# Attention by blocks of 128 queries with four heads at once, probabilities scaled ahead of their transposes

## The chip, the cores and the metric

The kernel runs on one core of a Trainium2 chip. The metric is the device time of one launch in microseconds (us). A core has five engines with a queue each: PE (TensorE, matmuls and transposes; PEld is its weight load), ACT (ScalarE), DVE (VectorE), POOL (GpSimd) and SP, which here only issues transfers. The engines meet at semaphores, and each works off its own list of instructions in order.

## What is computed

A transformer block in float32: `x = x + LN(attention(LN(x)))`, then `x = x + LN(ffn(LN(x)))`, where the second part is a mixture of 32 experts. The change is in the attention:

```python
# B, T, M = 4, 1024, 512 tokens; G = 4 groups of H = 4 query heads, D = 128
q = jnp.einsum('bim,ghmd->bghid', x, w_aq)      # rope on q and k
k = jnp.einsum('bim,gmd->bgid', x, w_ak)
v = jnp.einsum('bim,gmd->bgid', x, w_av)
s = jnp.einsum('bghid,bgjd->bghij', q * qk_mult, k * qk_mult)
s = s - 1e30 * mask                              # causal: i < j masked
p = jax.nn.softmax(s, axis=-1)
o = jnp.einsum('bghij,bgjd->bghid', p, v)
r = jnp.einsum('bghid,ghdm->bim', o, w_ao)
```

## The kernel before, in words

A product of two float32 matrices is made of three matmuls in the type fp32r (`mm3`, lines 886 to 888): high × high, high × low and low × high, where each operand was split into a high part (a copy that rounds) and a low part (the difference). So each matrix that PE writes and is to multiply again is read twice from PSUM: ACT copies the high part, then DVE subtracts to get the low part.

The loops run over 4 batches `b` and 4 groups `g`: 16 iterations. On PE and DVE the groups are unrolled inside a loop over batches; on ACT a loop over groups lies in one over batches. The order of the work on each engine is written out by hand. One iteration has these stages.

- **Projections.** `project(t)` for 8 tiles of 128 tokens: 4 chunks of a 512-wide and a 256-wide `mm3` (q for four heads; k and v), into the two slots of the PSUM tile `S` in turn. ACT copies the 768 columns out (line 769), DVE and POOL apply the rope (lines 575 to 586, 424, 425), PE transposes the result (lines 943, 946), ACT and DVE split it (lines 761, 566).
- **Score rows.** A row is 128 queries of one head against all keys up to them, 128 to 1024 wide: `scores` on PE into a slot of `S`, the negated maximum on DVE (line 598), the exponential with its sum on ACT (line 777), the reciprocal of the sum on DVE (line 604).
- **Units.** The work after that goes by 16 units of one head and 256 queries, in an order that mixes short and long ones (`UNITS`). For each pair of key tiles PE transposes the probabilities into one of two slots of `TP` (`transpose_pair`, line 986), ACT copies the high part `pth` (line 785), DVE makes the low part `ptl` (line 610), and `value_pair` multiplies by v. There are 40 such pairs in an iteration. At a unit's end `spread` transposes the two columns of reciprocals over a PSUM area (line 994, two transposes), ACT copies that (line 842), DVE multiplies (line 616), and POOL splits the product into `oTh` and `oTl` (lines 454, 456).
- **Output projection.** `project_out` for 8 query tiles, 4 heads × `mm3` of 512 columns each; DVE adds the result to `racc`. Four of the eight (`PROJECT_LAST`) are made among the first score rows of the next group, and for the last group of a batch directly behind it.
- **Beside it** run small pieces (`beside`): the normalization of two tiles of the next batch and of two tiles of the batch before, with some transposes and router logits on PE.

The lists of each engine and the functions called are in the code below.

Of the kernel before, what the change touches and what calls it, by code (L numbers as in the profile page):

```python
# [29 lines left out]
P = 128  # L30
# [33 lines left out]


X_STAT, X_NORM, X_TURN, X_LOW = {0: 0, 1: 1}, {1: 0, 3: 1}, {2: 0, 4: 1}, {3: 0, 5: 1}
R_STAT, R_NORM, R_ADD = {3: 0, 7: 1}, {5: 0, 8: 1}, {5: 0, 8: 1}
A_STAT, A_SCALE = {6: 0, 9: 1}, {7: 0, 10: 1}
H_NORM, H_TURN = {7: 0, 11: 1}, {8: 0, 14: 1}
LOGITS, TOP, KEEP = {10: 0, 15: 1}, {11: 0, 15: 1}, {13: 0, 16: 1}  # L70
EXTRA = {2: 1, 4: 2, 8: 3, 10: 4, 14: 5, 15: 6}
SIDE = 6
EARLY = [(u, 0) for u in range(len(UNITS) // 2 + 2, len(UNITS) - 2, 2)]
RELOAD = 8
# [6 lines left out]
def wait_apart(eng, sem, value):  # L81


    value = eng.to_reg(value)
    eng.wait_ge(sem, 1)
    eng.wait_ge(sem, value)
# [5 lines left out]

HALFU = len(UNITS) // 2


PROJECT_AT = {HALFU + n: [IB * BLOCKS[0][n] + a for a in range(IB)] for n in range(2)}
PROJECT_LAST = [IB * ib + a for ib in BLOCKS[1] for a in range(IB)]


OUTPUTS = [("r", t) for t in PROJECT_LAST]  # L100
OUTPUTS += [x for u in range(len(UNITS)) for x in [("r", t) for t in PROJECT_AT.get(u, [])] + [("o", u)]]
PROJECTED = [n for kind, n in OUTPUTS if kind == "r"]
FINAL = PROJECTED[len(PROJECT_LAST):] + PROJECT_LAST
# [15 lines left out]
def attention(nc, x, w_aq, w_ak, w_av, w_ao, norm_w, router_w, sg, su, sd, const, x2_d, h_d, r_d, xt_d, topi, coef, shared, wsh, wsl):  # L119
    with ExitStack() as ctx:  # L120
# [15 lines left out]
        prob = sb("prob", [P, 2, IB, T])  # L136
        pth, ptl = sb("pth", [P, 2, M], F32R), sb("ptl", [P, 2, M], F32R)
        oTh, oTl = sb("oTh", [P, 2, H, IB * P], F32R), sb("oTl", [P, 2, H, IB * P], F32R)
        racc = sb("racc", [P, NT, M])
        work = sb("work", [P, NT, M])  # L140
        lgt = sb("lgt", [P, 2, E])
# [11 lines left out]
        onorm = sb("onorm", [P, IB * P])  # L153
        negmax, rsum, rinv = sb("negmax", [P, 4]), sb("rsum", [P, 4]), sb("rinv", [P, 4])
# [9 lines left out]
        short = flat[:, 0:2 * IB * (T // 2)].rearrange("p (n a t) -> p n a t", n=2, a=IB)  # L164
        raw = [flat[:, i * PW:(i + 1) * PW] for i in range(2)]
        t1 = [flat[:, 2 * PW + i * RW:2 * PW + (i + 1) * RW] for i in range(2)]
        t2 = [flat[:, 2 * PW + (2 + i) * RW:2 * PW + (3 + i) * RW] for i in range(2)]
        slotA, slotB, slotC, slotD = (flat[:, 2048 + i * M:2048 + (i + 1) * M] for i in range(4))
# [7 lines left out]
        xin = prob[:].rearrange("p a b t -> p (a b t)").rearrange("p (t m) -> p t m", m=M)  # L176
# [4 lines left out]
        def probs(u, a):  # L181

            if u == 0:
                return prob[:, 1, a]
            return (short if UNITS[u][0] < NIB // 2 else prob[:])[:, u // 2 % 2, a]

        def bank(kind, n):

            return O[:, OUTPUTS.index((kind, n)) % 2]

        def slot(parts, u):

            ib, h = UNITS[u]
            return parts[:, ib // (NIB // 2), h]

# [15 lines left out]
        s_done = sem("s_done")  # L211
        s_read = sem("s_read")
# [5 lines left out]
        pv_done = sem("pv_done")  # L218
        o_hi = sem("o_hi")
        o_split = sem("o_split")  # L220
        o_free = sem("o_free")
        r_done = sem("r_done")


# [2048 lines left out]
```

## Time and profile before

| | us |
|---|---|
| median of 3 runs (3603.1 to 3612.1) | 3607.4 |
| span of the profiled execution | 3595.0 |
| PE busy in it | 3377.7 |
| DVE busy | 2172.0 |
| POOL busy | 1725.4 |
| ACT busy | 1618.2 |

The profile is one execution. Its span runs from the first to the last instruction; the time of the profiled execution as a whole was not recorded, and the median lies 12.4 us above the span. The attention takes the span's first 2425 us, the experts the rest. A busy matmul counts with its whole way through the array, so matmuls that follow each other overlap; how fast they go is read from the starts of two that follow each other in the timeline.

### The profile page before, as it was taken

The page shows a single profiled execution, that of the slowest core. Times are in us where ns is not written, and L with a number is a line of the kernel's source. Part 1 is how long each engine was busy: PE and PEld are TensorE (multiplying, and loading weights), DVE is VectorE, ACT ScalarE, POOL GpSimd, SP SyncE. Part 2 cuts the span into 40 slices and gives each one's busy share as a digit, 9 for nine tenths or more (in the row PEclk, how much of TensorE's full clock was granted, in tenths as well). Part 3 has the DMA queues.
Part 4 walks back from the last instruction along what each step waited for, and adds up shares of the span by engine and source line. Part 5 has one row for each costly group of instructions (what it writes and reads, how often), then busy time and mean ns, then how long its engine had stood idle before and what let it go on. Part 6 is the DMA issues. An engine that isn't in the chain of part 4 may idle for free. (4 is left out here: it accounts for less than half of the span.)

```text
span 3595.0 us, 74355 instructions
## 1 busy us (share of the span) xinstructions
PE 3377.7 (94%) x20374; PEld 2897.4 (81%) x20375; DVE 2172.0 (60%) x4752; ACT 1618.2 (45%) x3639; POOL 1725.4 (48%) x2228
## 2 busy tenths in 40 slices
PE   6999999999999999999999999985898999999987
PEld 5888888888888888888878888874687878788766
DVE  6666665666666566666656666656764454454448
ACT  2544545445454354544535445443122555555544
POOL 2645435444354353644536445354522555555548
PEclk9999999999999999999999999996899999999999
DMA  2211103111021220210312102026333888888877
GB/s 78 75 33 39 60 19 113 58 39 60 19 66 42 78 83 21 64 43 29 111 42 63 44 28 68 22 83 230 109 106 90 185 204 179 195 187 185 188 174 267
DMA packets 232290, 339.46 MB, mean 94 GB/s; under 512 B 20848, under 2 KB 106096, under 8 KB 231184
## 3 DMA queue, kind: packets, MB, share of 16 engines
q1 hardware_dynamic: 198672, 244.43, 21.2%
q0 software_dynamic: 33280, 91.02, 12.8%
q8 instruction: 152, 2.49, 0.3%
q14 instruction: 186, 1.52, 0.1%
HBM read 225.00 MB, written 110.38 MB: 93 GB/s over the span
## 5 line engine op out<-in xcount | busy, mean ns | idle before, releaser
L610 DVE TENSOR_TENSOR ptl<-TP,pth 128x512 fp32r<-128x512 f32 (+1 forms) x640 | 407.5, 637 | 268.1 <-ACT pth L785 257.8
L785 ACT CAST pth<-TP 128x512 fp32r<-128x512 f32 (+1 forms) x640 | 346.9, 549 | 332.8 <-PE TP L986 329.2
L886 PE MATMUL O<-pth,vh 128*128 128x256 f32 (+1 forms) x1280 | 402.1, 314 | 27.2 <-DVE ptl L610 24.1
L598 DVE TENSOR_REDUCE negmax<-S 128x1 f32<-128x384 f32 (+7 forms) x512 | 379.6, 747 | 32.6 <-PE S L971 27.1
L888 PE MATMUL O<-pth,vl 128*128 128x256 f32 (+1 forms) x1280 | 359.1, 281 | 0.0
L887 PE MATMUL O<-ptl,vh 128*128 128x256 f32 (+1 forms) x1280 | 358.8, 280 | 0.0
L886 PE MATMUL S<-wph,shared 128*128 128x512 f32 (+1 forms) x1024 | 353.6, 345 | 1.7 <-DVE shared L551 1.7
L887 PE MATMUL S<-wpl,shared 128*128 128x512 f32 (+1 forms) x1024 | 346.2, 338 | 0.0
L888 PE MATMUL S<-wph,shared 128*128 128x512 f32 (+1 forms) x1024 | 345.0, 337 | 0.0
L777 ACT ACTIVATE prob<-S,negmax 128x768 f32<-128x768 f32 (+5 forms) x288 | 266.1, 924 | 138.9 <-DVE negmax L598 138.9
L424 POOL TENSOR_TENSOR work<-work,cst 128x320 f32<-128x320 f32 x128 | 133.1, 1040 | 407.1 <-ACT work L769 407.1
L1724 POOL DMA_INDIRECT acc_d<-yb,idy x144 | 229.4, 1593 | 200.6 <-ACT yb L1775 184.3
L886 PE MATMUL S<-kTh,shared 128*128 128x512 f32 (+3 forms) x768 | 300.5, 391 | 25.7 <-ACT work L777 9.0
L769 ACT COPY work<-S 128x768 f32<-128x768 f32 x128 | 102.6, 801 | 416.8 <-PE S L888 229.8
L886 PEld LDWEIGHTS O<-pth,vh 128*128 128x128 f32 x1280 | 244.7, 191 | 54.5 <-DVE ptl L610 32.0
L454 POOL TENSOR_SCALAR oTh<-onorm 128x256 fp32r<-128x256 f32 x256 | 104.2, 407 | 354.6 <-DVE onorm L616 354.1
L986 PE MATMUL TP<-cst,prob 128*128 128x128 f32 x1776 | 270.5, 273 | 0.0
L888 PE MATMUL S<-kTh,qTl 128*128 128x512 f32 (+3 forms) x768 | 265.9, 346 | 0.0
L887 PE MATMUL S<-kTl,shared 128*128 128x512 f32 (+3 forms) x768 | 264.7, 345 | 0.0
L887 PEld LDWEIGHTS O<-ptl,vh 128*128 128x128 f32 x1280 | 243.1, 190 | 0.0
L1102 PE MATMUL S<-weh,hTh 128*128 (+1 forms) x576 | 240.2, 417 | 2.2 <-DVE wel L1816 2.2
L888 PEld LDWEIGHTS O<-pth,vl 128*128 128x128 f32 x1280 | 241.8, 189 | 0.0
(319 smaller groups left out, 9318.0 us busy)
## 6 DMA issues: line engine op xcount, KB each, us to landing
raww<-in_L_ffn_w_dram SPq DMA_DIRECT2D x95, 512.0 KB, 9.3
stage<-in_L_attn_w_aq_dram SPq DMA_DIRECT2D x68, 256.0 KB, 2.8
stage<-in_L_attn_w_ao_dram SPq DMA_DIRECT2D x64, 256.0 KB, 2.6
work<-in_L_attn_x_dram SPq DMA_DIRECT2D x64, 256.0 KB, 2.8
xt_d<-work SPq DMA_DIRECT2D x64, 256.0 KB, 2.9
a<-acc_d SPq DMA_DIRECT2D x64, 256.0 KB, 4.1
shared<-xt_d POOLq DMA_DIRECT2D x6, 2048.0 KB, 11.3
h_d<-work SPq DMA_DIRECT2D x40, 256.0 KB, 3.0
```

The costliest lines, as they stand in the source:

```text
L424: nc.gpsimd.tensor_tensor(dst[:, :, 0, :], src[:, :, 1, :], tab, ALU.mult)
L454: nc.gpsimd.tensor_scalar(slot(oTh, u), onorm[:], 1.0, 1.0, ALU.mult, ALU.mult).then_inc(o_hi, 1)
L598: nc.vector.tensor_reduce(negmax[:, n % 4:n % 4 + 1], S[:, a, 0:(IB * ib + a + 1) * P], AX_X, ALU.max, negate=True).then_inc(max_ready, 1)
L610: nc.vector.tensor_tensor(ptl[:, n % 2, 0:w], TP[:, n % 2, 0:w], pth[:, n % 2, 0:w].bitcast(F32), ALU.subtract).then_inc(tp_lo, 1)
L777: nc.scalar.activation(probs(u, a)[:, 0:w], S[:, a, 0:w], ACT.Exp, bias=negmax[:, n % 4:n % 4 + 1], accum_out=rsum[:, n % 4:n % 4 + 1]).th ...
L785: nc.scalar.copy(pth[:, n % 2, 0:w], TP[:, n % 2, 0:w]).then_inc(tp_hi, 1)
L886: mm(out, ah, bh, start=first, stop=False)
L887: mm(out, ah, bl, start=False, stop=False)
L888: return mm(out, al, bh, start=False, stop=last)
L986: ins = nc.tensor.transpose(TP[:, n % 2, m * P:(m + 1) * P], probs(u, a)[:, j * P:(j + 1) * P], ident)
L1102: nc.tensor.matmul(out, ah, bh, start=first, stop=False)
L1724: nc.gpsimd.indirect_dma_start(acc_d[s], bass.IndirectOffsetOnAxis(ap=idy[:, s:s + 1], axis=0), yb[:, s], None, compute_op=ALU.add).then_i ...
```

## The change

The units are replaced by 36 steps (`STEPS`): a step is one tile of 128 queries `u`, one key tile `j ≤ u`, and all four heads, so one `mm3` of 512 columns. The query tiles go in rising order. The score rows go in the same order, four heads of a tile behind each other; the table `ROWS_AT` says beside which step a row is made, `RESULT_AT` says where a tile's output projection is made.

```diff
+STEPS = [(u, j) for u in range(NT) for j in range(u + 1)]
+FILLS = [("p", t) for t in range(NT - 1)] + [("s", k) for k in range(H - 1)] + [("p", NT - 1)] + [("s", k) for k in range(H - 1, NROW)]
+ROWS_AT = {(0, 0): (10, 11), (1, 0): (12, 13), (1, 1): (14,), (2, 0): (15,), (2, 1): (16,), (3, 0): (17,), (3, 1): (18,), (3, 2): (19,)}
+ROWS_AT.update({(u, j): (H * (u + 1) + j,) for u in range(4, NT - 1) for j in range(H)})
+RESULT_AT = {(1, 1): 0, (2, 1): 1, (3, 2): 2, (4, 3): 3, (5, 4): 4, (6, 3): 5}
...
+                def scale(k):
+                    wait_apart(pool, rinv_ready, it * NROW + k + 1)
+                    p = probs(k // H, k % H)
+                    nc.gpsimd.tensor_scalar(p, p, rinv[:, k % 8:k % 8 + 1], 1.0, ALU.mult, ALU.mult).then_inc(scaled, 1)
...
+                def rope_start(t):
+                    v.wait_ge(s_read, it * SG + (FILL_OF[("p", t)] + 1))
+                    nc.vector.tensor_tensor(vl[:, t], S[:, t % 2, RW:PW], vh[:, t].bitcast(F32), ALU.subtract)
...
+            def turn_step(it, n):
+                u, j = STEPS[n]
+                if j == 0:
+                    pe.wait_ge(scaled, it * NROW + H * (u + 1))
...
+            def value(it, n):
+                u, j = STEPS[n]
+                pe.wait_ge(tp_lo, it * TG + (NT + 2 * NT + n + 1 + 2))
...
+                mm3(O[:, u % 2], vh[:, j], vl[:, j], pth[:, n % 2], ptl[:, n % 2], j == 0, j == u).then_inc(pv_done, 1)
...
+                    for j in range(NT):
+                        if j + 1 < NT:
+                            turn_step(before, late + j + 1)
+                        project(j // MC, j % MC)
+                        value(before, late + j)
+                        if j == 3:
+                            out_project(before, NT - 2)
```

- **Scaling.** POOL multiplies each row of probabilities in SBUF by its reciprocal (`scale`), 32 instructions of 128 to 1024 columns in an iteration, and the first transposes of a query tile wait for its four rows. `spread`, ACT's copy of it, DVE's product and POOL's two split instructions per unit are gone. In their place ACT copies the finished output tile to `oTh` (`hi_out`) and DVE subtracts (`lo_out`), 8 times each, 512 wide.
- **Rope.** ACT copies v by itself and 640 columns; DVE reads the cosine product's and v's operand from PSUM. A slot of `S` that held a projection is therefore free when both ACT and DVE have read it (`s_read` and `p_read`).
- **Order.** The last projection is cut into its four chunks, and the first three score rows, all in slot 0, lie between them. The last query tile's 8 steps lie between the 8 chunks of the next group's first two projections, and so over the edge between two iterations. This goes over the edge of a batch too.
- **Loops.** The first four iterations are written out, on ACT the first one; PE and DVE then loop over three batches, ACT over fifteen iterations.
- **Room.** Small tiles get a buffer `slots` of their own, and `negmax`, `rsum` and `rinv` eight columns.

Three places as the built programs have them. The first is PE between the last projection (`wph` × tokens into `S`) and the first score rows (`kTh` × queries into `S`). Before, with transposes of a rope tile (`TP<-cst,work`) around the first row:

```order
L943 MATMUL TP<-cst,work 128x128 [waits tp_lo]
L943 MATMUL TP<-cst,work 128x128 x3
L945 REGISTER_ALU
L946 MATMUL TP<-cst,work 128x128 [waits tp_lo]
L962 REGISTER_ALU [waits tp_lo]
L886 MATMUL S<-kTh,shared 128x384 [waits s_read]
L887 MATMUL S<-kTl,shared 128x384
L888 MATMUL S<-kTh,qTl 128x384
L971 MATMUL S<-mskb,idb 128x128
```

Now, from the last matmul of the projection's second chunk:

```order
L1027 MATMUL S<-wph,shared 128x256
L1025 MATMUL S<-kTh,shared 128x128 [waits s_read]
L1026 MATMUL S<-kTl,shared 128x128
L1027 MATMUL S<-kTh,qTl 128x128
L1124 MATMUL S<-mskb,idb 128x128
L1025 MATMUL S<-wph,shared 128x512
L1026 MATMUL S<-wpl,shared 128x512
L1027 MATMUL S<-wph,shared 128x512
L1025 MATMUL S<-wph,shared 128x256
L1026 MATMUL S<-wpl,shared 128x256
L1027 MATMUL S<-wph,shared 128x256
L1025 MATMUL S<-kTh,shared 128x128 [waits s_read]
```

What moved: a projection's chunk now stands between two score rows that use the same slot, and each row waits for `s_read` of the one before it.

The second is a unit's or step's product with v on PE. Before, the end of a short unit (`O<-pth,vh`), the two transposes of reciprocals and the next pair's transposes:

```order
L886 MATMUL O<-pth,vh 128x256 [waits tp_lo]
L887 MATMUL O<-ptl,vh 128x256
L888 MATMUL O<-pth,vl 128x256
L886 MATMUL O<-pth,vh 128x128
L887 MATMUL O<-ptl,vh 128x128
L888 MATMUL O<-pth,vl 128x128
L991 ISA
L994 MATMUL O<-cst,rinv 128x128 [waits rinv_ready]
L994 MATMUL O<-cst,rinv 128x128
L986 MATMUL TP<-cst,prob 128x128 [waits tp_lo]
L986 MATMUL TP<-cst,prob 128x128 x3
```

Now, the step (1, 0) with the transposes of the next step behind it, which are the first of query tile 2:

```order
L1025 MATMUL O<-pth,vh 128x512 [waits r_free,tp_lo]
L1026 MATMUL O<-ptl,vh 128x512
L1027 MATMUL O<-pth,vl 128x512
L1050 MATMUL TP<-cst,work 128x128 [waits tp_lo,scaled]
L1050 MATMUL TP<-cst,work 128x128 x3
L1025 MATMUL S<-kTh,shared 128x512 [waits s_read]
```

What moved: six matmuls became three of 512 columns, the pair behind them is gone, and the transposes wait for `scaled`.

The third is DVE around step (4, 3), where the last row of query tile 5 is made (L676 is the row's maximum, L684 a reciprocal, L604 the low part of the transposed probabilities, L615 or L617 takes an output projection's result). Only now:

```order
L604 TENSOR_TENSOR ptl<-TP,pth 128x512 [waits tp_hi]
L684 RECIPROCAL rinv<-rsum 128x1 [waits scaled,s_read]
L676 TENSOR_REDUCE negmax<-S 128x1 [waits s_done]
L615 COPY racc<-O 128x512 [waits r_done]
L684 RECIPROCAL rinv<-rsum 128x1 [waits scaled,s_read]
L604 TENSOR_TENSOR ptl<-TP,pth 128x512 [waits tp_hi]
L609 TENSOR_TENSOR oTl<-O,oTh 128x512 [waits o_hi]
```

What stands there: the reciprocal of the row whose maximum is just above comes behind the copy of an output projection's result, which waits for `r_done`.

## Rows read from the trace of the kernel before

**Rows 1.** The page: the span and TensorE's busy time

```profile
span 3595.0 us, 74355 instructions
...
PE 3377.7 (94%) x20374; PEld 2897.4 (81%) x20375; DVE 2172.0 (60%) x4752; ACT 1618.2 (45%) x3639; POOL 1725.4 (48%) x2228
```

**Rows 2.** Busy time by stretch: the attention, and one group's iteration in it

```profile
core 0: us, PE busy (x) PEld busy (x) DVE busy (x) ACT busy (x) POOL busy (x), PEclk, DMA share, GB/s
...
90.00:2425.00 2335.00, 2261.03 (x14939) 1983.41 (x14937) 1474.81 (x3175) 1093.26 (x2572) 1104.19 (x1666) 1.00 0.17 54
...
328.00:474.30 146.30, 143.71 (x953) 126.25 (x952) 93.99 (x202) 69.08 (x164) 69.45 (x104) 1.00 0.14 44
```

**Rows 3.** Timeline of ScalarE: the first instruction of three iterations (start, duration)

```profile
474.28 1.28 ACT L769 ACT_TABLE_LOAD   x1 [2.63 <-issue]
...
620.93 1.28 ACT L769 ACT_TABLE_LOAD   x1 [2.95 <-issue]
...
775.26 1.28 ACT L769 ACT_TABLE_LOAD   x1 [2.45 <-issue]
```

**Rows 4.** Timeline at the end of a batch's last group

```profile
614.35 0.49 PE L986 MATMUL TP<-cst,prob 128*128 128x128 f32 x3
...
614.80 0.28 PE L887 MATMUL O<-ptl,vh 128*128 128x256 f32 x1
...
614.92 0.28 PE L888 MATMUL O<-pth,vl 128*128 128x256 f32 x1
...
614.95 0.48 ACT L785 CAST pth<-TP 128x384 fp32r<-128x384 f32 x1 [1.35 <-PE TP L986]
...
615.47 0.56 DVE L610 TENSOR_TENSOR ptl<-TP,pth 128x384 fp32r<-128x384 f32 x1 [1.14 <-ACT pth L785]
...
616.08 0.39 PE L886 MATMUL O<-pth,vh 128*128 128x256 f32 x1 [0.53 <-DVE ptl L610]
...
616.54 0.22 PE L886 MATMUL O<-pth,vh 128*128 128x128 f32 x1
...
616.82 0.40 PE L994 MATMUL O<-cst,rinv 128*128 128x128 f32 x2
...
619.67 0.63 PE L886 MATMUL O<-woh,oTh 128*128 128x512 f32 x1 [2.45 <-POOL oTl L456]
...
620.11 0.63 PE L887 MATMUL O<-wol,oTh 128*128 128x512 f32 x1
...
626.40 0.39 PE L887 MATMUL O<-wol,oTh 128*128 128x512 f32 x1
...
626.63 0.39 PE L888 MATMUL O<-woh,oTl 128*128 128x512 f32 x1
```

**Rows 5.** VectorE's costliest groups in the attention, by shape

```profile
L610 DVE TENSOR_TENSOR ptl<-TP,pth 128x512 fp32r<-128x512 f32 x382 | 264.1, 691 | 177.1 <-ACT pth L785 166.9
...
L575 DVE TENSOR_TENSOR work<-work,cst 128x640 f32<-128x640 f32 x120 | 135.8, 1132 | 75.3 <-ACT work L769 75.3
...
L585 DVE TENSOR_TENSOR work<-work 128x320 f32<-128x320 f32 x120 | 58.0, 483 | 0.6 <-issue 0.6
...
L604 DVE RECIPROCAL rinv<-rsum 128x1 f32<-128x1 f32 x508 | 54.4, 149 | 0.0
...
L598 DVE TENSOR_REDUCE negmax<-S 128x1 f32<-128x128 f32 x64 | 17.5, 274 | 0.0
```

**Rows 6.** ScalarE's groups in the attention, by shape

```profile
L785 ACT CAST pth<-TP 128x512 fp32r<-128x512 f32 x382 | 225.6, 591 | 253.6 <-PE TP L986 253.2
...
L769 ACT COPY work<-S 128x768 f32<-128x768 f32 x120 | 96.2, 801 | 387.9 <-PE S L888 214.2 <-DVE work L586 173.5
...
L777 ACT ACTIVATE work<-S,negmax 128x128 f32<-128x128 f32 x64 | 23.6, 368 | 77.0 <-DVE negmax L598 77.0
```

**Rows 7.** GpSimd's groups in the attention, by shape

```profile
L424 POOL TENSOR_TENSOR work<-work,cst 128x320 f32<-128x320 f32 x120 | 124.8, 1040 | 369.8 <-ACT work L769 369.8
...
L454 POOL TENSOR_SCALAR oTh<-onorm 128x256 fp32r<-128x256 f32 x256 | 104.2, 407 | 354.6 <-DVE onorm L616 354.1
```

More of the change, by code:

```diff
@@ L90, in flatten @@
     return t[:].rearrange("p c n -> p (c n)")
[L93 to L103, printed above, removed]
+FINAL = list(range(NT))
 CHUNKS = [("c", 0), ("c", 1), ("x", 0), ("x", 1), ("x", 2), ("x", 3), ("c", 0), ("x", 4), ("c", 1), ("x", 5), ("x", 6), ("x", 7)]
@@ L179, in attention, with probs @@
         sin = cst[:, C_SIN:C_SIN + NT * HALF].rearrange("p (t c) -> p t c", t=NT)
[L181 to L194, printed above, removed]
+        place = {0: 0, 1: 512, 3: 1536, 5: 1024, 7: 0, 2: 0, 4: 1536, 6: 0}
+        def probs(u, h):
+            at, w = place[u] + h * (u + 1) * P, (u + 1) * P
+            return (prob if u in (0, 1, 3, 5, 7) else flat)[:, at:at + w]
         def chunk(k):
@@ L696, in _, with lo_step, lo_out @@
-            with v.Fori(0, B) as b:
-                for g in range(G):
-                    iteration(b, g, {0: "middle", 1: "last"}.get(g, ""))
+            def lo_step(it, n):
+                v.wait_ge(tp_hi, it * TG + (NT + 2 * NT + n + 1))
+                nc.vector.tensor_tensor(ptl[:, n % 2], TP[:, n % 2], pth[:, n % 2].bitcast(F32), ALU.subtract).then_inc(tp_lo, 1)
+            def lo_out(it, u):
+                v.wait_ge(o_hi, it * NT + u + 1)
+                nc.vector.tensor_tensor(oTl[:, u % 2], O[:, u % 2], oTh[:, u % 2].bitcast(F32), ALU.subtract).then_inc(o_split, 1)
@@ new lines, in _ @@
+            for g in range(G):
+                iteration(g, g - 1 if g else None, 0, g)
+            with v.Fori(1, B) as b:
+                for g in range(G):
+                    it = v.snap(b * G + g)
+                    iteration(it, v.snap(it - 1), b, g)
+            end = N - 1
+            for n in range(NSTEP - NT + 1, NSTEP):
+                lo_step(end, n)
+                if n == NSTEP - NT + 2:
+                    top(end, 1)
+                if n == NSTEP - NT + 4:
+                    add_result(end, NT - 2, False)
@@ L847, in _ @@
+            iteration(0, None)
+            with act.Fori(1, N) as i:
+                it = act.snap(i)
+                iteration(it, act.snap(it - 1))
+            end = N - 1
+            for n in range(NSTEP - NT + 1, NSTEP):
+                hi_step(end, n)
+                if n == NSTEP - NT + 3:
+                    keep(end, (2 * end + NTILE - NT) % NTILE, 1)
+            hi_out(end, NT - 1)
             act.wait_ge(x2_out, 16 + 32 * B * G)
@@ L1076, in _ @@
-                    if g == G - 1:
-                        behind, mb = pe.snap(it + 1), pe.snap(m0 + MG)
-                        for t in PROJECT_LAST:
-                            project_out(t, behind, mb)
+                    iteration(it, pe.snap(it - 1), b, g)
+            end = N - 1
+            for n in range(NSTEP - NT, NSTEP):
+                if n + 1 < NSTEP:
+                    turn_step(end, n + 1)
+                value(end, n)
+                if n == NSTEP - NT + 3:
+                    out_project(end, NT - 2)
```

1033 lines of the change are left out of this document (542 added, 491 removed).

## Prediction

> **What bounds the kernel now.** I read the page first, for the engine that is never long idle: PE is busy 3377.7 of 3595.0 us [rows 1]. The windows then say where: in the attention PE is busy 2261 of 2335 us, and in one iteration 143.7 of 146.3, so it waits 2.6 us there, while DVE is at 94, POOL and ACT at 69 [rows 2]. ScalarE's first instructions give the length of an iteration: 146.7 us from 474.3 to 620.9, but 154.3 to the next one, since a batch ends there [rows 3]. That makes a mean of (3 × 146.65 + 154.3) / 4 = 148.6. In the timeline I read how fast matmuls follow each other: 512 columns every 0.23 us (0.231 over longer stretches), 256 every 0.12 (0.118), a triple of 128 columns in 0.28, the two reciprocal transposes 0.12 each, a transpose 0.11 [rows 4]. So PE's pace is that of its columns, and only work that is taken off it, or waits that are put on it, move the time. The experts behind the attention aren't touched.
>
> Added up at these spacings, an iteration's matmuls take: projections 96 × (0.231 + 0.118) = 33.5, output projections 96 × 0.231 = 22.2, probability transposes 144 × 0.109 = 15.7, rope transposes 3.9, rows (72 matmuls of 512 columns, 24 each of 384, 256 and 128, and the masks) 27.2, products with v 27.2, reciprocal transposes 32 × 0.12 = 3.9, side work 3.5: 137.1 us. The 9.2 that are left of 146.3 are 2.6 of waits and 6.6 at some 166 places where a matmul comes behind a wait, 0.04 each. A place where PE really stood costs more: the matmul after the wait of 0.53 us needs 0.22 to its neighbour in place of 0.12 [rows 4], so 0.1.
>
> **The change, part by part** (per iteration).
>
> *Taken off PE.* The 32 reciprocal transposes: −3.9. The products: 64 × 3 × 0.118 + 16 × 0.284 = 27.2 now, 36 × 3 × 0.231 = 24.9 after: −2.3. The columns are the same, so the halved count of matmuls gains only this. Places with waits fall from 166 to 134: −1.3. The end of a batch has no special form any more: −7.7 in one iteration of four, −1.9 in the mean.
>
> *ACT, DVE, POOL.* The output tile costs the same columns as before on ACT and DVE. The cosine product, 1.13 us with both operands in SBUF (L575), is nearer L610, one operand in PSUM, 0.69 for 512 columns: 0.83 for 640. POOL loses 16 × (0.41 + about 0.7) and gets 32 scalings of 0.3 to 1.05 us (from L454, 0.41 for 256 columns, and about 0.08 more per 100): about +4 us on 69 [rows 5 to 7]. None becomes the bound by its sum.
>
> *Waits put on PE: the short rows.* I walk the four queues from the end of the seventh projection (time 0) to the end of step (1, 1). Durations: maximum 0.27 for 128 columns, exponential 0.37 and 0.2 for its sum, copy of 640 columns about 0.7 (between L785 and L769), `pth` 0.59, `ptl` 0.69, rope's sums 0.48 twice, its crossed products 0.9 twice on POOL, reciprocal 0.15, and 0.03 to 0.1 per hop [rows 4 to 7].
> The row 0 waits for both readers of the slot: ACT until 1.1, DVE's v and cosine product until 2.15. PE is there at 1.04: 1.1 lost. Row 2 waits for row 1's maximum, which on DVE lies behind a tile's `qTl` (ready 5.0) and `kTl`, then for its exponential until 6.55; PE is there at 5.7: 0.9. Row 4 waits for row 3's exponential behind the copy of the last projection: 0.5. Row 6: row 4's maximum lies behind the rope's cosine product and `qTl` on DVE: 0.9. Row 8: row 6's maximum behind the rope's sums: 0.9. The first step's transposes wait for a `kTl` and `qTl` that waited for them: 0.8. Row 12: 0.6. Step (2, 0)'s transposes wait for `scaled`: ACT works off the copy of a side tile (0.8), `oTh`, `pth` before DVE gets to the reciprocals of rows 10 and 11, and POOL scales two rows of 384: 1.9. In all 7.6 us of waits, and 27 restarts at 0.1: 10.3 where the matmuls take 20.0. PE ends step (1, 1) at 30.3.
>
> *Waits further on.* The maximum of a tile's last row is followed on DVE by the result of an output projection (the third place in the order), 2.8 us of PE. The reciprocal comes 3.7 us after the row, POOL's scaling ends at 4.7, PE is at the next tile's transposes after 2.8 + 0.74 = 3.5: 1.2 lost, for tile 4 and for tile 5; tiles 6 and 7 have steps between. A step without a row takes PE 0.49 + 0.74, and the way from transposes over ACT and DVE to the product is 0.6 + 0.59 + 0.69 and hops = 2.05 (1.73 where 384 columns go, 614.35 to 616.08 [rows 4]), against 1.7 of work: 0.35 at some three places, 1.0. POOL's last two weight splits follow row 31's scaling and end 0.6 after PE wants the new weights. ACT's jump back, 2.45 to 2.95 us [rows 3], now falls between two steps: the table load of 1.28 us stands only once in the new program, and PE's cover leaves 0.5. Together 4.5. The other 107 places at 0.04: 4.3.
>
> So an iteration is 137.1 − 3.9 − 2.3 = 130.9 of matmuls, 10.3, 4.5 and 4.3: 150.0, against 148.6: +1.4, and 16 times that +22 us. If none of the new waits appeared, it would be 130.9 + 5.4 = 136.3 or −197 us; the other bound is below.
>
> *The jumps of PE.* Before, output projections lay ahead of PE's jump in its queue and covered it. Now one `mm3` of 0.7 us does. No row shows an uncovered jump of PE: its bounds are nothing and ScalarE's 2.95 [rows 3] plus what a halved clock costs. The granted clock drops to 1.2 GHz after the wait of 2.45 us at 619.67: matmuls of 512 columns then start every 0.44 instead of 0.23, about 1.6 us in all over eight of them [rows 4]. I take 2 jumps of 2.5 and 1.6 and 2 for the entry: +10, and 0 to 15 as the range.
>
> **Sum:** 22 + 10 = 32 us, on the median 3607: 3640 us. The sum is one of differences, so the 12 us between span and median stay as they are.
>
> **A rule weighed.** The row shows 1.13 us for the cosine product of 640 columns, more than 2 × 0.48 for the two sums of 320 [rows 5], and it runs while POOL makes its crossed products. The Trainium skill (SBUF — State Buffer, Who interferes with whom) says that GpSimd and a VectorE instruction with two inputs in SBUF exclude each other for a whole instruction. By it the rope's sums, two SBUF inputs, now meet scalings and splits that POOL didn't have there. In rows: one of the eight, tile 7's, is on PE's path, and a POOL instruction of 0.4 (L454) to 1.04 us (L424) ahead of it costs that much: 16 × 0.4 to 1.0 = 6 to 17 us. It could make the forecast 3646 to 3657. The same rule speaks for the cosine product's new operand in PSUM, which I had from L610 already.
>
> **Rivals.**
> - *Most of the short rows' waits don't appear, and it gets faster.* If the four engines overlap better than my walk (a hop less in each round, DVE's instructions ending in each other's shadow), half of the 12 us of waits go: −6 × 16 = −96, +32: 3545; with a third gone 3575. It decides at 2 us of 12. For it: before, PE waits only 2.6 us in an iteration, with the same kinds of chain. Against: those chains had 11 us of output projections and long rows between them. Chance 0.31; I put it at 3565.
> - *The clock.* PE works 20 of 30 us around the short rows. If it drops to 1.2 GHz there each time, as after the 2.45 us wait, 16 × 1.6 to 3.2 = 26 to 51 us come on top: 3665 to 3690. For it: the waits of 1.1 and 1.9 us. Against: the only wait in these rows that a drop follows is 2.45 us long, and none here is. Chance 0.12.
> - *It evens out.* Gains of 9.4 and new waits just balance, 3597 to 3618. Chance 0.14.
>
> **How the numbers follow.** The forecast, 3640 with its own range 3618 to 3665, has 0.43. Slower by over 0.3% is that and the clock's case: 0.54. Within 0.3% (11 us, about what a measurement of this kernel tells from no change): 0.14. Faster: 0.32. The range 3545 to 3700 takes in the rivals but for 0.2: the far side of the first (3500 and less) and a clock low for longer.
>
> **What would show it.** The L994 group is gone, products with v are 1728 matmuls of 512 columns that start 0.23 us apart. PE's idle time in a regular iteration is 10 to 14 us, not 2.6. The list of waits shows PE waiting at the first score rows for ACT's exponentials and DVE's p_read, and at transposes for POOL's scaling, some 2 us for query tile 2 and about 1.2 for tiles 4 and 5. The last tile's steps have no wait over 0.6. Iterations are all of one length, near 150 us, but the ones with a jump of PE. If PE's idle time stays under 8 us, the walk is wrong and the time is below 3600. If POOL is busy over 80 us in an iteration, its scaling costs more than L454 says, and all tiles wait for it.

## The result and the profile after

The changed kernel takes 3935.44 us (median of 4 runs, 3929.81 to 3940.3) where the kernel before, on the same chip, takes 3605.24: a ratio of 1.0912, 95% interval 1.0894 to 1.0929. The forecast was 3640, its range ended at 3700. The direction was right; the loss is ten times the one forecast.

The page of the kernel after (its span, and busy time by engine), against [rows 1]:

```profile
span 3928.0 us, 67193 instructions
PE 3432.2 (87%) x17749; PEld 2818.0 (72%) x17751; DVE 2140.6 (54%) x4432; ACT 1620.4 (41%) x3560; POOL 1808.0 (46%) x2228
```

The same stretch by stretch: the attention, and one group's iteration, against [rows 2] (columns: stretch, its length, busy us and instructions of PE, PEld, DVE, ACT and POOL, granted clock, DMA share, GB/s):

```profile
60.00:2700.00 2640.00, 2299.74 (x12277) 1891.83 (x12276) 1438.07 (x2851) 1087.56 (x2475) 1170.78 (x1638) 0.94 0.15 46
925.70:1095.20 169.50, 147.75 (x790) 121.06 (x788) 92.11 (x182) 69.49 (x158) 74.59 (x105) 0.94 0.13 38
```

This iteration is 23.2 us longer, 169.5 against 146.3; from one first score row to the next the others take 167 to 174 us, where they took 140 to 163. Three things make the 23.2 up. PE is idle for 21.75 us and not 2.6: +19.1. The granted clock is 0.94, so 0.06 × 169.5 = 10.2 us are added to the matmuls. What is left, 147.75 − 10.2 = 137.5 of busy time against 143.7, is 6.2 less, which is the 3.9 + 2.3 that the forecast took off. DVE, ACT and POOL are busy for 92, 69 and 75 us of 169: none of them is near its limit. So the time went into waits and the clock, not into work. Over 16 iterations that is +306, +163 and −99; with the batch ends' longer form gone (−31) it comes to about 340.

The whole loss lies in the attention. The mask's product in each score row, before and after (first and last start us):

```profile
L971 PE MATMUL S<-mskb,idb x512: 229/230/234, 75.4 to 2389.8; 128*128 128x128 bf16 x171
```

```profile
L1124 PE MATMUL S<-mskb,idb x512: 228/230/331, 77.2 to 2722.2; 128*128 128x128 bf16 x171
```

From the first to the last it is 2314 us before and 2645 after: 331 more, as much as the whole program has.

PE's waits over the whole program (engine, tile and line, what it waited for: total us, times, longest):

```profile
PE TP L1050 <- POOL work L429: 114.0, 48, 3.1
PE S L1025 <- DVE work L663: 64.3, 16, 4.1
PE TP L1050 <- POOL prob L429: 54.4, 32, 3.3
PE S L1025 <- ACT prob L911: 33.7, 50, 1.0
...
PE O L1142 <- DVE racc L617: 22.1, 12, 1.9
PE S L1025 <- POOL wpl L361: 15.9, 13, 1.3
...
PE TP L1050 <- issue: 6.8, 2, 3.4
```

And the waits of one iteration in order of time (the bracket at the end is what PE waited before the row's matmul):

```profile
919.47 0.48 PE L1025 MATMUL S<-kTh,shared 128*128 128x128 f32 x1 [4.05 <-DVE work L663]
...
928.79 0.39 PE L1025 MATMUL S<-kTh,shared 128*128 128x256 f32 x1 [0.44 <-ACT prob L911]
931.27 0.39 PE L1025 MATMUL S<-kTh,shared 128*128 128x256 f32 x1 [0.65 <-ACT prob L911]
933.39 0.44 PE L1025 MATMUL S<-kTh,shared 128*128 128x384 f32 x1 [0.95 <-ACT prob L911]
936.11 1.09 PE L1050 MATMUL TP<-cst,prob 128*128 128x128 f32 x8 [0.70 <-DVE qTl L653]
...
944.94 0.66 PE L1050 MATMUL TP<-cst,work 128*128 128x128 f32 x4 [1.84 <-POOL work L429]
...
971.69 0.66 PE L1050 MATMUL TP<-cst,work 128*128 128x128 f32 x4 [2.31 <-POOL work L429]
...
989.31 0.66 PE L1050 MATMUL TP<-cst,prob 128*128 128x128 f32 x4 [2.72 <-POOL prob L429]
...
1010.07 0.66 PE L1050 MATMUL TP<-cst,work 128*128 128x128 f32 x4 [3.05 <-POOL work L429]
...
1031.06 0.66 PE L1142 MATMUL O<-cst,slots 128*128 128x128 f32 x4 [1.77 <-DVE racc L617]
```

They read like this. Among the short rows, rows 4, 6 and 8 wait 0.44, 0.65 and 0.95 us and the first step's transposes 0.70, where the walk of the four queues had 0.5, 0.9, 0.9 and 0.8; row 2's 0.9 is missing (it waits 0.7 us in two of the sixteen iterations). Tile 2's transposes wait 1.84 (forecast 1.9). But the first score row waits 4.05 (forecast 1.1), tiles 4 and 5 wait 2.31 and 2.72 (forecast 1.2 each), tile 6 waits 3.05 and the turn of the norm-2 block 1.77, where the forecast had none.

Now the clock. Stretches around waits of that list:

```profile
935.00:937.00 2.00, 1.30 (x12) 1.01 (x11) 1.43 (x4) 1.32 (x5) 1.76 (x3) 1.00 0.00 0
...
943.00:945.00 2.00, 0.16 (x2) 0.06 (x2) 2.00 (x6) 0.74 (x3) 1.14 (x2) 1.00 0.00 0
945.00:947.00 2.00, 2.00 (x9) 1.44 (x10) 1.54 (x6) 1.29 (x4) 0.81 (x3) 0.68 0.00 0
947.00:949.00 2.00, 2.00 (x6) 1.52 (x6) 0.61 (x2) 0.78 (x2) 1.52 (x3) 0.50 0.00 0
949.00:951.00 2.00, 2.00 (x10) 1.65 (x9) 0.20 (x1) 0.00 (x0) 0.00 (x0) 0.96 0.00 0
...
923.00:925.00 2.00, 2.00 (x9) 1.84 (x8) 0.95 (x3) 0.75 (x2) 0.00 (x0) 0.50 0.00 0
...
1031.00:1033.00 2.00, 1.89 (x12) 1.47 (x12) 0.76 (x3) 1.65 (x5) 0.00 (x0) 1.00 0.00 0
```

The clock column is 1.00 behind waits of 0.95 and 0.70. It falls to 0.50, the 1.2 GHz level, after the wait of 1.84 us, and stays there for some 3 us of work; after the 4.05 us it is still there at 925. But it is 1.00 right behind the wait of 1.77 us that ends at 1031.06, so length alone does not decide. Counted over the attention (a drop counts when it begins between the start of the wait and 2.5 us after its end), the clock fell behind all 15 waits of 3.9 us and more at the first score row, all 16 of 3.0 at tile 6, 14 of 16 of 2.6 to 3.3 at tile 5, 11 of 16 of 2.1 to 2.3 at tile 4, 10 of 16 of 1.8 at tile 2, and none of 15 of 1.6 to 1.9 at the norm-2 block's turn. To add it up over the attention I take windows of 10 us and twice (1 − clock) of each: 341 us at 1.2 GHz after, 7 before. Work that takes 341 us there takes half of that at 2.4 GHz, so about 170 of the 330 us are the clock's. (In some 20 of the 341 us PE stands idle, and idle time is not stretched: about 160 is nearer.) The same sum is given for each kernel below ("at half clock"; the column has two digits, so it is good to some 10 us).

### The profile page after: what moved, and what is told of

Its sections match the earlier page's. It is cut to its first block and busy times, and to the rows that moved or that the text cites. A ratio compares the mean times of both kernels' runs of the same rounds, so it can differ in the third digit from the quotient of the medians.

```text
span 3928.0 us, 67193 instructions
## 1 busy us (share of the span) xinstructions
PE 3432.2 (87%) x17749; PEld 2818.0 (72%) x17751; DVE 2140.6 (54%) x4432; ACT 1620.4 (41%) x3560; POOL 1808.0 (46%) x2228
## 3 DMA queue, kind: packets, MB, share of 16 engines
q14 instruction: 131, 1.07, 0.1%
## 5 line engine op out<-in xcount | busy, mean ns | idle before, releaser
L604 DVE TENSOR_TENSOR ptl<-TP,pth 128x512 fp32r<-128x512 f32 x576 | 396.8, 689 | 657.6 <-ACT pth L840 657.4
L840 ACT CAST pth<-TP 128x512 fp32r<-128x512 f32 x576 | 334.3, 583 | 365.0 <-PE TP L1050 362.3
L429 POOL TENSOR_SCALAR prob<-prob,rinv 128x128 f32<-128x128 f32 (+4 forms) x320 | 235.7, 739 | 523.6 <-DVE rinv L684 523.6
L676 DVE TENSOR_REDUCE negmax<-S 128x1 f32<-128x896 f32 (+7 forms) x512 | 377.2, 745 | 93.8 <-PE S L1124 93.6
L911 ACT ACTIVATE prob<-S,negmax 128x128 f32<-128x128 f32 (+4 forms) x320 | 226.3, 709 | 475.4 <-DVE negmax L676 475.4
L1025 PE MATMUL S<-kTh,shared 128*128 128x512 f32 (+3 forms) x768 | 322.8, 420 | 110.0 <-DVE work L663 64.3
L1025 PE MATMUL S<-wph,shared 128*128 128x512 f32 (+1 forms) x1024 | 378.4, 370 | 17.3 <-POOL wpl L361 15.9
L429 POOL TENSOR_SCALAR work<-work,rinv 128x384 f32<-128x384 f32 (+2 forms) x192 | 153.2, 800 | 391.5 <-DVE rinv L684 391.5
L1025 PE MATMUL O<-pth,vh 128*128 128x512 f32 x576 | 270.8, 470 | 6.0 <-DVE ptl L604 5.1
L1050 PE MATMUL TP<-cst,prob 128*128 128x128 f32 x1344 | 211.3, 284 | 72.1 <-POOL prob L429 54.4
L1025 PEld LDWEIGHTS S<-kTh,shared 128*128 128x128 f32 x768 | 159.1, 207 | 145.7 <-DVE work L663 51.0
L1050 PE MATMUL TP<-cst,work 128*128 128x128 f32 x960 | 163.3, 298 | 114.0 <-POOL work L429 114.0
L1050 PEld LDWEIGHTS TP<-cst,prob 128*128 128x128 f32 x1344 | 170.3, 146 | 127.7 <-POOL prob L429 71.6
```

The lines of the kernel that those rows point to most:

```text
L429: nc.gpsimd.tensor_scalar(p, p, rinv[:, k % 8:k % 8 + 1], 1.0, ALU.mult, ALU.mult).then_inc(scaled, 1)
L604: nc.vector.tensor_tensor(ptl[:, n % 2], TP[:, n % 2], pth[:, n % 2].bitcast(F32), ALU.subtract).then_inc(tp_lo, 1)
L676: nc.vector.tensor_reduce(negmax[:, k % 8:k % 8 + 1], S[:, slot_of(("s", k)), 0:(k // H + 1) * P], AX_X, ALU.max, negate=True).then_inc(ma ...
L840: nc.scalar.copy(pth[:, n % 2], TP[:, n % 2]).then_inc(tp_hi, 1)
L911: nc.scalar.activation(probs(u, k % H), S[:, slot_of(("s", k)), 0:w], ACT.Exp, bias=negmax[:, k % 8:k % 8 + 1], accum_out=rsum[:, k % 8:k ...
L1025: mm(out, ah, bh, start=first, stop=False)
```

## The experiments

All ratios are against the kernel before, run on the same chip in between. Its medians beside these runs lie between 3602 and 3605 us, so a difference of a few us between two runs says nothing.

**e_fill: is it the clock?**

```diff
+if j == 0 and u in (2, 4, 5, 6):          # turn_step, ahead of the wait for `scaled`
+    for _ in range(10): mm(TP[:, n % 2], vh[:, 0], woh[:, 0], start=True, stop=True)
...
 project(NT - 1, 0)
+pe.wait_ge(r_free, it * NT + 2)
+for _ in range(16): mm(O[:, 0], wph[:, 0, 0:P], wph[:, 0, 0:QW], start=True, stop=True)
 scores(0)
```

> This run leaves the changed kernel's work as it is and adds matmuls without a use on PE at the places where it waits: 16 of 512 columns (3.7 us at full clock) ahead of the first score row, where it waits 4.05 us, and 10 (2.3 us) ahead of the first transposes of query tiles 2, 4, 5 and 6, where it waits 1.8 to 3.1 us. Theory 'the clock': a good part of the 330 us is that the granted clock falls behind each of these waits; with PE kept at work it stays up (mean granted clock of an iteration from 0.94 to above 0.98) and the time falls by 60 to 130 us, to 3805 to 3875. Theory 'waits alone': the clock costs nothing that a wait doesn't cover, so the time stays at 3935 or rises by up to 30 where a filler overshoots its wait.

Measured 3802.33, ratio 1.0561 (1.0543 to 1.0578): 133 us less, with more work. That is just past the range's gain. At half clock it is for 48 us, not 341; half of those 293 is 147. So some 40 to 45% of the loss is the clock's, and that is shown and not argued. Why it is not the whole 147 is in the trace: between the first and the last score row PE's busy time at half clock falls from 326 to 47 us, which is worth 139. PE's idle time there falls from 339 to 149 us, by 190. Its whole busy time is 2306 us before the edit and 2370 with it, so the useless matmuls take 64 + 139, some 204 us: 14 more than they save in idle time. The stretch is 126 us shorter (2645 to 2519), which is 139 − 14.

**e_rowmax: the long tiles' ring.** In `iteration` on DVE, for query tiles 4 to 6:

```diff
+early = u >= 4 and j < H
+if early:
+    for k in ROWS_AT[(u, j)]: row_max(k)
 if j < u:
     lo_step(it, n + 1)
 for k in behind:
     recip(k)
...
 for k in behind:
-    row_max(k)
+    if not early: row_max(k)
```

> One edit to the changed kernel, on VectorE alone: in query tiles 4 to 6 a row's maximum is taken ahead of the low part of the next step's probabilities, not behind it. Theory 'a ring': in these steps each row's maximum waits for a low part, that for ScalarE's high part, that for the exponential of the row before, and that for its maximum, so a step takes the ring's sum (about 3.4 us in tile 5) and not PE's 2.5; with the ring open the waits ahead of the first transposes of tiles 5 and 6 and the one at the side transposes (2.7, 3.1 and 1.8 us) fall by half or more: 6 us an iteration and 2 to 4 us of clock, 130 to 160 us in all, 3775 to 3805. Rival, my forecast's reading: the lag comes from the reciprocal behind the output projection's result and from POOL's scaling alone; then the run stays within 30 us of 3935.

Measured 3725.67, ratio 1.0342 (1.0325 to 1.0359): 210 us less, more than the 130 to 160 expected and the largest single cause. What it undoes is seen in the kernel after, steps with a row of 896 columns each:

```profile
1003.08 1.01 ACT L911 ACTIVATE work<-S,negmax 128x896 f32<-128x896 f32 x1 [1.82 <-DVE negmax L676]
...
1004.08 0.58 ACT L840 CAST pth<-TP 128x512 fp32r<-128x512 f32 x1
...
1004.69 0.69 DVE L604 TENSOR_TENSOR ptl<-TP,pth 128x512 fp32r<-128x512 f32 x1 [1.64 <-ACT pth L840]
1005.30 0.15 DVE L684 RECIPROCAL rinv<-rsum 128x1 f32<-128x1 f32 x1
1005.37 1.07 DVE L676 TENSOR_REDUCE negmax<-S 128x1 f32<-128x896 f32 x1
...
1006.47 1.01 ACT L911 ACTIVATE work<-S,negmax 128x896 f32<-128x896 f32 x1 [1.82 <-DVE negmax L676]
```

From exponential to exponential it is 3.39 us, and each member waits for the one ahead: the exponential (1.01, and 0.19 for its sum) holds `pth` back on ACT, `pth` (0.58) releases `ptl` (0.69), which stands ahead of the row maximum on DVE (0.15 and 1.07), which releases the next exponential. Neighbours overlap by some 0.1 us, so from start to start it is 1.00 + 0.61 + 0.68 + 1.10 = 3.39. PE's work in a step is some 2.4 us. PE itself isn't in the ring, it runs ahead by the buffers that it has, and is then stopped by `scaled` of the tile's last row. With the maximum ahead of the low part:

```profile
1086.16 1.09 DVE L681 TENSOR_REDUCE negmax<-S 128x1 f32<-128x896 f32 x1 [0.78 <-PE S L1134]
...
1088.63 1.09 DVE L681 TENSOR_REDUCE negmax<-S 128x1 f32<-128x896 f32 x1 [0.71 <-PE S L1134]
```

A step takes 2.47 us, DVE waits for PE again, and in the list of waits the 114.0 and 54.4 us at the transposes become these, while the wait of 22.1 at the norm-2 block's turn is gone:

```profile
PE TP L1060 <- POOL work L434: 67.4, 45, 2.3
...
PE TP L1060 <- POOL prob L434: 26.2, 32, 1.2
```

At half clock 160 us instead of 341. So of the 210 us, 90 are the clock's and 97 are these three rows of waits.

What is left at the first transposes of tiles 4 and 5, in the same run:

```profile
1063.92 0.55 PE L1060 MATMUL TP<-cst,work 128*128 128x128 f32 x3 [2.31 <-POOL work L434]
...
1080.12 0.66 PE L1060 MATMUL TP<-cst,prob 128*128 128x128 f32 x4 [1.25 <-POOL prob L434]
```

Tile 5's wait has fallen from 2.72 to 1.25, and tile 6's is gone. Tile 4's is 2.31 as before: its rows are made beside the steps of tiles 2 and 3, where this edit changes nothing.

**e_cross: the first score row.** GpSimd's order:

```diff
-x_scale(0)
 cross(5)
-split_out(3)
-x_scale(1)
+x_scale(0)
 cross(6)
+x_scale(1)
+split_out(3)
```

> One edit to the changed kernel, on POOL alone: the scalings of the two side tiles come behind the crossed products of tiles 5 and 6 and the last split of the output weights behind tile 6's. Theory 'the lock': VectorE's two rope sums (0.48 us each by themselves, 0.82 and 1.55 beside a split) and the crossed products that wait behind them make the cosine product of tile 6 late, and PE waits 4.05 us at the first score row; with tile 6's products not behind a side scaling that waits for VectorE the wait falls to 1 to 2 us: 2 to 3 us and 1 us of clock an iteration, 50 to 65 us in all, 3870 to 3885. Rival: tile 6's cosine product is late for VectorE's own load; then the wait stays at 4 us and the time within 15 us of 3935.

Measured 3880.70, ratio 1.0777 (1.0756 to 1.0799): 55 us less, as expected. The first row's wait is 2.2 and not 4.05 us (35.6 us in all against 64.3), at half clock 285. Why it was 4.05, in the kernel after:

```profile
914.50 0.82 DVE L671 TENSOR_TENSOR work<-work 128x320 f32<-128x320 f32 x1 [1.57 <-POOL work L412]
...
915.07 1.38 POOL L361 TENSOR_TENSOR wol<-stage,woh 128x512 fp32r<-128x512 f32 x1
915.25 1.55 DVE L672 TENSOR_TENSOR work<-work 128x320 f32<-128x320 f32 x1
916.72 0.68 DVE L627 BATCH_NORM_STATS2 stx<-slots 128x6 f32<-128x512 f32 x1
...
917.60 0.69 DVE L653 TENSOR_TENSOR qTl<-TP,shared 128x512 fp32r<-128x512 f32 x1
...
918.61 0.81 DVE L663 TENSOR_TENSOR work<-S,cst 128x640 f32<-128x640 f32 x1
```

The rope's second sum takes 1.55 us instead of 0.48, exactly while GpSimd's split of a weight (L361) runs, and everything behind it on DVE, down to the cosine product (L663) that frees PE's slot, is late by that. And `cross(5)` itself stood behind `x_scale(0)` on GpSimd, whose statistics come from behind the rope on DVE. In e_cross that tile's two sums take 0.49 and 0.48 us. The edit changes both at once, the split beside the sums and the place of `cross(5)`, so how the 55 us are shared between them is open. The 2.2 us that remain are still twice the 1.1 of the forecast.

**e_late: two splits later still.** `split_out(2)` and `split_out(3)` behind the last crossed product.

> As e_cross, and two of the four splits of the output weights (each 0.6 and 1.3 us) are behind the last crossed product, so that no rope sum of tiles 4 to 7 runs beside a split. Theory 'the lock': VectorE's second rope sum is back near 0.48 us in these tiles, and the wait at the first score row falls to the 1.1 us of my walk: 70 to 90 us less than the changed kernel, 3845 to 3865. Rival: the splits behind make the first output projection wait for its weights, up to 2 us an iteration; then the gain is under e_cross's.

Measured 3904.62, ratio 1.0835 (1.0815 to 1.0855): 24 us more than e_cross: the rival. The first row's wait stays 35.0, and this row grows from 41.4 (longest 1.0) in e_cross:

```profile
PE S L1027 <- ACT prob L913: 58.3, 61, 2.3
```

The expected gain didn't come, and the rival's number came for another reason than its own. The edit does not do what it was made for: `split_out(2)`, now behind `scale(3)`, lies beside the rope's sums of tile 7.

```profile
1089.77 1.56 DVE L674 TENSOR_TENSOR work<-work 128x320 f32<-128x320 f32 x1
```

In e_cross this sum takes 0.49. Row 8, which waits for the exponential of a row whose maximum stands behind that sum on DVE, waits 2.03 us and more in all sixteen iterations instead of 0.96. Tile 4's two sums, which are back at 0.49 and 0.48, gave nothing: the first row's wait did not move.

**e_recip: the forecast's own mechanism for tiles 4 and 5.** The reciprocal of a tile's last row ahead of the output projection's sum on DVE:

```diff
+if (u, j) in ((3, 2), (4, 3), (6, 3)):
+    for k in behind: recip(k)
+    behind = ()
 if (u, j) in RESULT_AT:
```

> One edit to the changed kernel, on VectorE alone: at steps (3, 2), (4, 3) and (6, 3) the reciprocal of the row just made is taken ahead of the output projection's result, not behind it. My forecast gave 1.2 us to each of query tiles 4 and 5 for that order. If so, their waits (2.3 and 2.7 us) fall by about 1.2 each and with the clock the time by 40 to 60 us, to 3875 to 3895. Rival, the ring of row maximum, exponential and high part sets the lag of tiles 5 and 6: then only tile 4 gains, and the time falls by 15 to 30 us.

Measured 3940.09, ratio 1.0938 (1.0918 to 1.0958): nothing gained, neither the 40 to 60 us nor the rival's 15 to 30. The waits at the transposes stay (114.3 and 49.8), the one at the turn of the norm-2 block grows to 40.7 from 22.1. The wait for the next group's weights (`wpl`, 15.9), whose splits stand behind row 31's scaling, is gone, and what it gave is lost at that turn. Behind the ring the reciprocal's place does not count.

**f_three: the three together** (e_rowmax, e_recip, e_cross).

> The edits of e_rowmax, e_recip and e_cross together. If the three are separate causes, the gains add: 210 + 55 us and e_recip's, less some clock that they share: 3640 to 3670. Rival: they take each other's gain (the same wait shortened from several sides): not below 3700.

Measured 3634.51, ratio 1.0088 (1.0070 to 1.0106): 301 of the 330 us are given back by order alone, a little more than expected, at half clock 105. e_rowmax and e_cross add up to 265; 36 come on top. The waits say what they are. Tile 5's, 26.2 us in e_rowmax's list, is now this:

```profile
PE TP L1064 <- POOL prob L434: 2.8, 16, 0.2
```

And the 15.9 us for `wpl` are gone. That is 39 us of waits, at the two places where the reciprocal of a tile's last row was moved, (4, 3) and (6, 3). So once the ring is gone the reciprocal's place counts, at tile 5 by the 1.2 us per iteration of the forecast (no run had e_rowmax and e_recip alone). Tile 4's wait stays 2.31.

**f_all: the maximum first at every step from tile 1 on.**

> As f_three, and the maximum of a row stands ahead of the low part at every step with a row from query tile 1 on, not only in tiles 4 to 6. Theory 'a ring': tile 4's rows, made at tiles 2 and 3, run in the ring too, and its wait of 2.3 us and tile 2's of 1.8 us fall: 20 to 40 us less than f_three. Rival: in short tiles the product with v then waits for its low part, and nothing is gained or up to 15 us lost.

Measured 3673.52, ratio 1.0195 (1.0176 to 1.0215): 39 more than f_three, where the theory had 20 to 40 less and the rival up to 15 more. Tile 2's wait, in f_three and then in f_all:

```profile
1149.82 0.66 PE L1064 MATMUL TP<-cst,work 128*128 128x128 f32 x4 [1.83 <-POOL work L434]
```

```profile
1168.06 0.66 PE L1064 MATMUL TP<-cst,work 128*128 128x128 f32 x4 [3.04 <-POOL work L434]
```

The low part and the reciprocals come one maximum later there, and the wait for the scalings grows by 1.2 us, 19 of the 39 in 16 iterations; half clock is 143 us against 105, another 19. What breaks the ring in the long tiles costs in the short ones.

**f_move: f_all, with the last tile's output projection moved ahead of the first score row and the splits behind.**

> As f_all, and the last query tile's output projection (2.8 us of PE) stands behind the last projection's first chunk, just ahead of the first score row, where PE waits; the four splits of the output weights follow behind it. Theory 'cover': the wait at the first score row (1.9 us in e_cross, 4.05 in the changed kernel) is gone and with it a drop of the clock: 35 to 60 us less than f_all. Rival: the splits on POOL now delay the scalings of query tiles 1 and 2 or the first output projection, which takes more than the cover gives.

Measured 3657.08, ratio 1.0149 (1.0131 to 1.0167): 16 less than f_all, under half of the 35 to 60 expected. The first row's wait is covered, but waits for ACT's exponentials grow to 73.8 us.

**g_fill: f_three with useless matmuls in its waits** (8 ahead of the first score row, 4 ahead of tiles 2 and 4).

> f_three, whose three reorderings are kept, plus matmuls without a use where TensorE still waits in it: eight 512-column ones ahead of the first score row (1.8 us into a wait of 2.2), four ahead of the transposes of tile 2 (0.9 into 1.84) and of tile 4 (0.9 into 2.31). They save no work and no wait ends earlier. f_three had 99 us at half clock in the attention. Theory (half of what is left over the kernel before is the clock's): the stretch at half clock falls to under 40 us and the time by 25 to 45 us, to 3590 to 3610, which is level with the kernel before. Rival (the waits themselves cost all that is left, the clock nothing): 3625 to 3640.

Measured 3604.73, ratio 1.0002 (0.9993 to 1.0012), level with the kernel before, as expected. At half clock 10 us instead of 105; 30 us less, where half of 95 would be 47. As in e_fill the rest is overshoot: PE's idle time falls by 48 us, from 166 to 118, and the useless matmuls take some 62 (busy time 2188 and 2202, of it 105 and 10 at half clock).

**g_two: f_three with two more moves.**

```diff
-if (u, j) in ((3, 1), (5, 3)):            # DVE
+if (u, j) in ((3, 3), (5, 3)):
     h_stat(it, (u - 3) // 2)
 exp(0)                                    # ACT
+x_norm(it, 1)
 hi_tile(NT - 3)
...
-if (u, j) == (0, 0):
-    x_norm(it, 1)
```

> f_three plus two more moves inside the same order. VectorE takes the statistics of the first norm-2 block at step (3,3) and not at (3,1), where they waited for GpSimd's r_add and held the row maximum of row 19 back; ScalarE writes x_norm(1) behind the first exponential and not behind rows 10 and 11, where it stood ahead of the high part of tile 2's first step. Theory: the waits of 2.31 us ahead of tile 4 and of 1.84 us ahead of tile 2 go, 16 times 4.1 = 66 us at most, and 10 to 30 us of clock come with them: 3540 to 3590, faster than the kernel before. Rival: behind each stands the next member of the same chain (exponential, reciprocal, scaling, transposes in a row of hand-overs), so that half of each wait stays: 3590 to 3615.

Measured 3596.24, ratio 0.9981 (0.9968 to 0.9994): the rival's size. Tile 2 still waits 1.1 and tile 4 1.3 us (39.2 in all; 65.9 in f_three). About one of tile 4's 2.31 us is gone; of the two moves it is the statistics ahead of row 19's maximum that lie on its path, but neither was run alone. At half clock 54.

**g_move: g_two with the output projection moved.**

> g_two, with the output projection of the last query tile moved from behind the third projection block to just ahead of the first score row (1.3 us of matmuls lie there then), its sum on VectorE behind the projections' turns, and GpSimd's four splits of the weights behind the crossed products. Theory: the first score row's wait of 2.2 us goes, 20 to 35 us less than g_two with its clock. Rival: the splits, now late, hold the projections' last quarter or the scalings of tile 1 instead, as in e_late: within 10 us of g_two or above it.

Measured 3594.67, ratio 0.9984 (0.9974 to 0.9994), its rival. The 35.4 us of the first row are gone, at half clock it is for 84 us and not 54, and this has grown from 42.3:

```profile
PE S L1036 <- ACT prob L923: 73.5, 50, 2.5
```

**h_best: g_two with g_fill's matmuls.**

> g_two with g_fill's useless matmuls: eight of 512 columns ahead of the first score row (a wait of 2.2 us), four ahead of the transposes of tile 2 and of tile 4 (waits of 1.1 and 1.3). g_two spends about 54 us of its attention at half clock, g_fill about 10. Theory: the same fall of some 45 us, half of which is time, 22, and no wait longer than before: 3570 to 3582, faster than the kernel before by 0.6 to 0.9%. Rival: four matmuls (0.9 us) in waits of 1.1 to 1.3 us make the transposes late by themselves, 16 times 2 times up to 0.3 us, and eat half of it: 3585 to 3595.

Measured 3594.98 over 12 runs, ratio 0.9983 (0.9974 to 0.9992). The fillers did cut the waits at the transposes (10.8 us left), so the rival's reason is not it, and yet half clock fell only to 41. The trace shows another wait of 1.49 to 1.60 us in each of the sixteen iterations, here one of them:

```profile
1109.97 0.26 POOL L383 TENSOR_SCALAR scx<-mvx,scx 128x1 f32<-128x1 f32 x1 [0.17 <-POOL scx L381]
...
1110.27 0.81 ACT L865 ACTIVATE slots<-slots,scx 128x512 f32<-128x512 f32 x1 [0.92 <-POOL scx L383]
...
1113.22 0.33 PE L1038 MATMUL S<-kTh,shared 128*128 128x128 f32 x1 [1.55 <-ACT prob L925]
```

`x_norm(1)`, in its new place, waits there for GpSimd and holds a tile's high part, and with it the next row, back. The clock falls behind it, here and in five more of the sixteen:

```profile
1116.00:1118.00 2.00, 2.00 (x11) 1.70 (x9) 1.88 (x6) 1.16 (x4) 1.80 (x3) 0.50 0.00 0
```

In g_two that wait is longer than 1 us in five of the sixteen iterations only; why it differs is open, and another place for `x_norm(1)` was not tried.

So three variants of the changed kernel, g_two, g_move and h_best, are faster than the kernel before by 0.16 to 0.19%, with intervals that leave out no change, though under the 0.3% named in the prediction. From the first to the last score row it is 2316 us in g_two and 2311 in g_move, against 2314 before: their attention takes as long as before, and where the few us come from is not settled.

## Why the prediction was wrong

**Right: the work.** 6.2 us less of matmuls per iteration, no engine bound by its sum, the cosine product at 0.813 us (forecast 0.83), POOL's load (74.6 against 73).

**Right: the short rows.** Rows 4 to 12, the first step's transposes and step (2, 0) wait 0.4 to 1.84 us where the walk had 0.5 to 1.9; row 2's wait of 0.9 is seen in two iterations of sixteen. The rival that most of these don't appear fell. PE's two jumps without cover wait 3.4 us each; 2.5 was taken.

**Wrong, and the largest step: the long tiles.** "Waits further on" gave tiles 4 and 5 1.2 us each and the rest 2.1, 4.5 in all. Tiles 4 to 6 and the block's turn wait 2.31, 2.72, 3.05 and 1.77. The prediction walked the queues up to step (1, 1) only; behind it, it held each engine by its sum ("None becomes the bound by its sum") and let PE keep its own pace. Per step the sums do fit into PE's 2.4 us: DVE 0.69 + 0.15 + 1.07, ACT 1.01 + 0.19 + 0.58. But the order of the two queues ties them into one ring of 3.39 us, for each waits once for the other in a step. The ring makes the waits of tiles 5 and 6 and of the block's turn; e_rowmax, which changes that order alone, gives 210 us back. The mechanism that the forecast named there, the reciprocal behind the output projection's sum, gave nothing by itself in e_recip. It was real but hidden: with the ring gone tile 5 waits 1.25 us for it (e_rowmax), 0.2 without it (f_three). For tile 4 it was the wrong cause: its wait is 2.31 us in all of these, and about one of it went with g_two's two moves.

**Wrong in size: the first score row,** 1.1 forecast, 4.05 measured. The cause was in the prediction, as the rule weighed: the row of before showed two-input VectorE instructions growing beside GpSimd's. I priced it for one of the eight pairs of sums, tile 7's, and left it out of the total; the pair on the first row's path was tile 5's. The means by line are 668 and 1028 ns for the rope's sums after, 483 before [rows 5]:

```profile
L672 DVE TENSOR_TENSOR work<-work 128x320 f32<-128x320 f32 x128 | 131.5, 1028 | 0.0
...
L671 DVE TENSOR_TENSOR work<-work 128x320 f32<-128x320 f32 x128 | 85.5, 668 | 78.8 <-POOL work L412 77.3
```

That agrees with the Trainium skill (SBUF — State Buffer, Who interferes with whom), by which GpSimd and a VectorE instruction with two inputs in SBUF exclude each other. It goes both ways here: a scaling of 256 columns that GpSimd began 0.15 us into tile 7's first sum (1101.22) took 1.01 us, its neighbours 0.48, and the two sums kept 0.49 and 0.48. The cosine product, which now reads one input from PSUM, kept 0.81 throughout. e_cross, which moves one split and two small scalings, gives 55 us back; the forecast had 6 to 17 for it. Not every pair counts: in g_move the sums of tiles 0 to 6 are all back at 0.5, and it is no faster than g_two.

**Wrong in chance and size: the clock,** 0.12 and 26 to 51 us. The reason against it, that the only wait in the rows of before with a drop behind it is 2.45 us long, was one case. After waits of 1.8 us at tile 2 the clock falls too, in 10 iterations of 16, and with six waits of 1.77 to 4.05 us in each iteration it is low for 341 us, 160 to 170 us of the time. e_fill takes 133 of it away. The clock is no mechanism beside the others: it charges long waits a second time, on the whole by about what they cost themselves (e_rowmax: 97 of waits and 90 of clock; e_cross: 29 at the first row, of which some 12 come back at other rows, and 28).

**What stays open.** Why the clock falls behind one wait and not behind another of the same length. What makes up the rest of tile 4's wait and of the first score row's 2.2 us. How the 55 us of e_cross are shared between the split and the place of `cross(5)`.

## What to carry to other kernels

When the order of the queues is rewritten, don't stop at each engine's sum per step. Go around: from an instruction through whatever it releases on the next engine and what stands ahead of that there, back to its own successor. If that way is longer than the bound engine's step, the ring is the pace, even with every engine half idle, and swapping two instructions can break it.

Price a wait of 3 us or more on TensorE at twice its length, since in this kernel the granted clock fell behind nearly all of them; a wait of some 2 us had it behind it in about half of the cases, so give that a range. And where GpSimd's splits are moved next to VectorE's two-input instructions, let the one that starts second begin when the first ends, in each pair that lies on TensorE's path, not in one.

## What the runs showed of the hardware

- The granted clock fell to 1.2 GHz behind waits of 1.55 (h_best), 1.84 and 4.05 us and stayed there 3 to 6 us, with PE working; behind waits of 0.95 and 0.70 it stayed at 2.4.
- In between, the same wait had a drop behind it or not: the 2.2 us at the first score row in 13 of 15 cases in e_cross, in 6 of 15 in f_three and in 11 of 15 in g_two; the 1.9 us at the norm-2 block's turn in none of 15 after the change and in 9 of 15 in e_fill.
- Matmuls without a use, in a wait of PE, kept the clock up: 3802 against 3935 us with the work unchanged and some more added.
- A VectorE sum of 320 columns with both inputs in SBUF took 0.48 us alone and 1.55 when a GpSimd instruction of 1.38 us had begun 0.18 us ahead of it; where the sum began first, GpSimd's instruction was the one that grew, from 0.48 to 1.01 us. A product of 640 columns with one input in PSUM took 0.81 to 0.82 us in all 128 cases, 113 of them beside a GpSimd instruction.
